# The second projection of a mixture of experts with tokens streamed past the expert's matrix

**Profile.** One profiled execution on the slowest core, in us unless ns is written; L12 is line 12 of the kernel. 1 busy time (PEld: TensorE's weight loads), 2 busy tenths in 40 slices (PEclk: granted clock), 3 DMA queues, 4 the chain that ended last, 5 costly groups with the idle time before them and its releaser, 6 DMA issues.

```text
span 1677.4 us, 23374 instructions
## 1 busy us (share of the span) xinstructions
PE 1344.1 (80%) x8044; PEld 742.2 (44%) x8044; DVE 1048.3 (62%) x3040; ACT 631.0 (38%) x1333; POOL 447.5 (27%) x854
## 2 busy tenths in 40 slices
PE   5999999999999997998249755962667774778897
PEld 2434444444344433656226533732556563553332
DVE  5566666655645522243997997999787883315554
ACT  0355555555545553342023222211334351343222
POOL 2232321000000000002654654665343431002222
PEclk8799999999989997999668866957575665565555
DMA  3000000000000011226042105115020000000000
GB/s 93 14 16 2 15 17 16 1 16 2 5 12 2 1 51 29 75 64 144 1 98 72 51 25 120 51 39 98 14 62 1 7 1 13 7 1 1 1 0 26
DMA packets 63429, 52.95 MB, mean 32 GB/s; under 512 B 6272, under 2 KB 51104, under 8 KB 63152
## 3 DMA queue, kind: packets, MB, share of 16 engines
q1 hardware_dynamic: 55000, 36.38, 9.3%
q10 hardware_dynamic: 8312, 15.09, 3.0%
HBM read 37.23 MB, written 8.39 MB: 27 GB/s over the span
## 4 chain that ended last, share of the span: by engine, by line
DVE 29%; PE 22%; issue 3%; ACT 2%; SPq 2%; DMA 1%; POOL 1%; ACTq 0%; POOLq 0%; DVEq 0%
DVE terms L1065 5%; DVE terms L1070 5%; DVE hist L1073 4%; DVE sums L1068 3%; PE st_bank L1531 3%; PE st_bank L779 2%; PE st_bank L1341 2%; PE st_bank L769 2%; DVE x_sb L835 1%; PE pv_bank L769 1%; SPq L982 1%; PE st_bank L1502 1%; PE smax_bank L1519 1%; DVE o_seq L1110 1%; DVE mx L1417 1%
## 5 line engine op out<-in xcount | busy, mean ns | idle before, releaser
L469 PE MATMUL st_bank<-q_t,k_t 32*128 32x512 f32 (+4 forms) x1152 | 352.4, 571 | 7.0 <-ACT probs L637 5.8
L637 ACT ACTIVATE probs<-st_bank 128x512 f32<-128x512 f32 (+3 forms) x576 | 273.3, 527 | 223.6 <-PE st_bank L469 220.4
L469 PEld LDWEIGHTS st_bank<-q_t,k_t 32*128 32x128 f32 (+1 forms) x1152 | 120.8, 181 | 181.0 <-ACT probs L637 121.7
L449 PE MATMUL smax_bank<-k_t,q_t 32*128 32x512 f32 (+3 forms) x490 | 181.7, 577 | 6.6 <-DMA k_t<-qk_f 5.8
L662 POOL TENSOR_SCALAR sdev<-meanvar 128x4 f32<-128x4 f32 x24 | 5.7, 236 | 528.1 <-DVE meanvar L539 528.1
L449 PE MATMUL mix_bank<-k_t,q_t 32*128 32x512 f32 (+3 forms) x270 | 141.1, 603 | 0.0
L489 PE MATMUL pv_bank<-probs,v_aug 128*32 128x512 f32 (+4 forms) x1152 | 135.3, 542 | 2.6 <-ACT heads_T L649 1.8
L449 PE MATMUL st_bank<-k_t,q_t 32*128 32x512 f32 (+3 forms) x264 | 135.6, 595 | 0.1
L779 PEld LDWEIGHTS st_bank<-down,hidden 128*128 128x128 f32 x1024 | 122.3, 197 | 18.6 <-issue 11.8
L779 PE MATMUL st_bank<-down,hidden 128*128 128x128 f32 x1024 | 122.7, 280 | 4.6 <-DVE x_sb L835 4.6
L579 DVE TENSOR_REDUCE mx<-smax_bank 128x1 f32<-128x512 f32 x127 | 84.1, 686 | 48.1 <-PE smax_bank L449 24.3
(11 more groups left out here) (354 smaller groups left out, 2681.9 us busy)
## 6 DMA issues: line engine op xcount, KB each, us to landing
seqs<-scr_seq SPq DMA_DIRECT2D x40, 256.0 KB, 7.1
up<-in_up ACTq DMA_DIRECT2D x28, 256.0 KB, 2.9
down<-in_down ACTq DMA_DIRECT2D x28, 256.0 KB, 3.2
scr_seq<-dense SPq DMA_DIRECT2D x24, 256.0 KB, 2.3
q_t<-qk_f SPq DMA_DIRECT2D x32, 64.0 KB, 2.1
k_t<-qk_f SPq DMA_DIRECT2D x16, 73.6 KB, 2.2
x_sb<-in_x SPq DMA_DIRECT2D x4, 256.0 KB, 2.7
rope<-in_rope SPq DMA_DIRECT2D x1, 1024.0 KB, 5.9
```

The costliest lines, as they stand in the source:

```text
L449: m = pe.matmul(to[:, 0:w], q_t[at, g, qt * P:(qt + 1) * P], k_t[at, g, 0:w], start=True, stop=True)
L469: pe.matmul(score_banks[u % 3][0:kn, 0:T - q0], k_t[at, g, k0:k0 + kn], q_t[at, g, q0:T], start=True, stop=True).then_inc(a.st, 1)
L637: act.activation(probs[0:kn, q % NPR, k, 0:T - q0], score_banks[u % 3][0:kn, 0:T - q0], ACT.Exp).then_inc(a.ex, 1)
```

**Timings so far.**

| what | value |
|---|---|
| median of 3 runs | 1683.1 us (1680.13 to 1687.48) |
| the profiled execution, its own time | 1679.09 us |
| its span (first to last instruction) | 1677.4 us |
| mean granted TensorE clock | 0.792 of full speed |
| busy share, whole span: TensorE / VectorE / ScalarE / GpSimd | 80% / 62% / 38% / 27% |
| first of the four storing DMAs issued | at 1671.89 us |

**Task.**

```python
scores = sigmoid(xf @ gate_w.T)
_, sel = top_k(scores + expert_bias, 2)                # 2 of 8 experts
top_scores = take_along_axis(scores, sel, -1)
routed_in = xf[token_ids] * scores_sorted[:, None]     # token times its score
h = grouped_mm(bf16(routed_in), bf16(w_up))            # 128 -> 176
h = square(relu(bf16(h)))
routed_out = bf16(grouped_mm(h, bf16(w_down)))         # 176 -> 128
hs = square(relu(xf @ shared_w_up.T))                  # an expert for all tokens, f32
out = routed_out, summed over a token's experts, + hs @ shared_w_down.T
x = x + out
```

**Patch.**

`down` now holds the expert's matrix as the stationary one and streams 512 tokens, in two matmuls instead of eight; its output has the model dimension on the partitions, tokens along the row. The shared expert's second projection is turned in the same way. ScalarE rounds the outputs instead of VectorE, GpSimd sums them in a new tile `y_acc`, and once per chunk TensorE turns the sum back (`pe_back_y`, four transposes), which VectorE adds to `x_sb` (`dve_fin1`). Routing steps move one expert later, VectorE's part of it is split in two halves, and each chunk is stored by a DMA of its own.

```diff
@@ pe_route1
             if part == 0:
+                if c >= 2:
+                    pe.wait_ge(m1.fin, c - 1)
                 pe_norm(pe, c, m1)
@@ pe_ffn1
-            for b in range(B):
-                for k in range(2):
-                    m = pe.matmul(y_bank[0][:, b * P:(b + 1) * P], hs_2[0:HP[k], k, b * P:(b + 1) * P], sdown[0:HP[k], k, :],
-                                  start=(k == 0), stop=(k == 1))
+            for k in range(2):
+                m = pe.matmul(y_bank[0], sdown[0:HP[k], k, :], hs_2[0:HP[k], k, :], start=(k == 0), stop=(k == 1))
             m.then_inc(m1.sdown, 1)
...
-                for b in range(B):
-                    for k in range(2):
-                        m = pe.matmul(y_bank[(e + 1) % 2][:, b * P:(b + 1) * P], h2_bf[0:HP[k], e % 2, k, b * P:(b + 1) * P],
-                                      down1[0:HP[k], k, e, :], start=(k == 0), stop=(k == 1))
+                for k in range(2):
+                    m = pe.matmul(y_bank[(e + 1) % 2], down1[0:HP[k], k, e, :], h2_bf[0:HP[k], e % 2, k, :],
+                                  start=(k == 0), stop=(k == 1))
                 m.then_inc(m1.y, 1)
...
                 if e >= 1:
                     down(e - 1)
-                if e in (2, 3, 6) and c + 1 < NT:
-                    pe_route1(pe, c + 1, (2, 3, 6).index(e))
+                if e == 1 and c:
+                    pe_back_y(pe, c - 1)
+                if e in (3, 4, 7) and c + 1 < NT:
+                    pe_route1(pe, c + 1, (3, 4, 7).index(e))
             down(E1 - 1)
...
+        def pe_back_y(pe, c):
+            pe.wait_ge(m1.res, E1 * (c + 1))
+            for b in range(B):
+                m = pe.transpose(mix[:, b * P:(b + 1) * P], y_acc[:, c % 2, b * P:(b + 1) * P], ident[:, :])
+            m.then_inc(m1.back, 1)
@@ dve_route1: steps up to top1_f are half 0, the rest is half 1
-        def dve_route1(dve, c):
+        def dve_route1(dve, c, half):
...
@@ dve_ffn1
-            dve.wait_ge(m1.sdown, c + 1)
-            dve.tensor_tensor(x_sb[:, :, c, :], x_sb[:, :, c, :], y_bank[0].rearrange("p (b d) -> p b d", b=B), ALU.add).then_inc(m1.y_sb, 1)
             for e in range(E1):
...
-                if e >= 2:
-                    round_y(dve, c, e - 2)
...
-                if e == 5 and c + 1 < NT:
-                    dve_route1(dve, c + 1)
+                if e == 2 and c:
+                    dve_fin1(dve, c - 1)
+                if e in (5, 6) and c + 1 < NT:
+                    dve_route1(dve, c + 1, e - 5)
             square(dve, E1 * c + E1 - 1)
-            for e in range(E1 - 2, E1):
-                round_y(dve, c, e)
-
-        def round_y(dve, c, e):
+
+        def dve_fin1(dve, c):
+            dve.wait_ge(m1.back, c + 1)
+            dve.tensor_tensor(x_sb[:, :, c, :], x_sb[:, :, c, :], mix.rearrange("p (b d) -> p b d", b=B), ALU.add).then_inc(m1.fin, 1)
+
+        def act_round_y(act, c, e):
             n = E1 * c + e
-            dve.wait_ge(m1.y, n + 1)
+            act.wait_ge(m1.y, n + 1)
             if n >= 2:
-                dve.wait_ge(m1.res, n - 1)
-            dve.tensor_copy(y1[:, n % 2, :, :], y_bank[(e + 1) % 2].rearrange("p (b d) -> p b d", b=B)).then_inc(m1.y_sb, 1)
+                act.wait_ge(m1.res, n - 1)
+            act.activation(y1[:, n % 2, :], y_bank[(e + 1) % 2], ACT.Copy).then_inc(m1.y_sb, 1)
@@ pool_ffn1
-                pool.tensor_tensor(x_sb[:, :, c, :], x_sb[:, :, c, :], y1[:, n % 2, :, :], ALU.add).then_inc(m1.res, 1)
+                pool.tensor_tensor(y_acc[:, c % 2, :], y_acc[:, c % 2, :], y1[:, n % 2, :], ALU.add).then_inc(m1.res, 1)
@@ act_ffn1
+            act.wait_ge(m1.sdown, c + 1)
+            if c >= 2:
+                act.wait_ge(m1.back, c - 1)
+            act.activation(y_acc[:, c % 2, :], y_bank[0], ACT.Copy).then_inc(m1.y_sb, 1)
             for e in range(E1):
...
                     act.activation(hr_bf[0:HP[k], e % 2, k, :], ring[2 * (e % 2) + k][0:HP[k], :], ACT.Relu).then_inc(m1.relu, 1)
-                if e in (2, 3, 6) and c + 1 < NT:
-                    act_route1(act, c + 1, (2, 3, 6).index(e))
+                if e:
+                    act_round_y(act, c, e - 1)
+                if e in (3, 4, 7) and c + 1 < NT:
+                    act_route1(act, c + 1, (3, 4, 7).index(e))
+            act_round_y(act, c, E1 - 1)
@@ the store, and the ends of two engines' programs
-            sp.wait_ge(m1.res, NT * E1)
-            for b in range(B):
-                sp.dma_start(out[b].rearrange("(c p) d -> p c d", p=P), x_sb[:, b, :, :]).then_inc(s_out, 16)
-            sp.wait_ge(s_out, 16 * B)
+            for c in range(NT):
+                sp.wait_ge(m1.fin, c + 1)
+                sp.dma_start(out[:, c * P:(c + 1) * P, :].rearrange("b p d -> p b d"), x_sb[:, :, c, :]).then_inc(s_out, 16)
+            sp.wait_ge(s_out, 16 * NT)
...
+            pe_back_y(pe, NT - 1)
...
+            dve_fin1(dve, NT - 1)
```

More of the change, by code:

```diff
@@ L266, in decoder @@
         hs_2 = sm("hs_2", [P, 2, T])
-        y1 = sm("y1", [P, 2, B, D], BF16)
+        y1 = sm("y1", [P, 2, T], BF16)
+        y_acc = sm("y_acc", [P, 2, T])
         ffn1.close()
@@ L1465, in decoder @@
         m1 = signals("ffn1", "init load cast logits sig bias top idx idxf sa sb sel wgt wsplit wtr wT pick rin up relu sq "
-                     "sup srelu ssq sdown y y_sb res", at=norm_turn("m"))
+                     "sup srelu ssq sdown y y_sb res back fin", at=norm_turn("m"))
         ffn1_loads = [(gate1_w[:, :], "gate1_w"), (bias1[:, :, :], "bias1"), (up1_f[:, :, :], "up1"), (down1_f[:, 0, :, :], "down1_a"),
@@ L1541, in pe_ffn1 @@
                     down(e - 1)
-                if e in (2, 3, 6) and c + 1 < NT:
-                    pe_route1(pe, c + 1, (2, 3, 6).index(e))
+                if e == 1 and c:
+                    pe_back_y(pe, c - 1)
+                if e in (3, 4, 7) and c + 1 < NT:
+                    pe_route1(pe, c + 1, (3, 4, 7).index(e))
             down(E1 - 1)
-        def dve_route1(dve, c):
-            dve.wait_ge(m1.sig, c + 1)
-            dve.tensor_tensor(biased1[:, :, :], scores1[:, :, :], bias1[:, :, :], ALU.add).then_inc(m1.bias, 1)
-            dve.wait_ge(m1.bias, c + 1)
+        def pe_back_y(pe, c):
+            pe.wait_ge(m1.res, E1 * (c + 1))
@@ L1550, in dve_route1 @@
             for b in range(B):
-                dve.max(top1_v[:, b, :], biased1[:, b, :]).then_inc(m1.top, 1)
-            for b in range(B):
[L1553 to L1567, removed]
+                m = pe.transpose(mix[:, b * P:(b + 1) * P], y_acc[:, c % 2, b * P:(b + 1) * P], ident[:, :])
@@ new lines, in pe_back_y @@
+            m.then_inc(m1.back, 1)
+        def dve_route1(dve, c, half):
+            if half == 0:
+                dve.wait_ge(m1.sig, c + 1)
+                dve.tensor_tensor(biased1[:, :, :], scores1[:, :, :], bias1[:, :, :], ALU.add).then_inc(m1.bias, 1)
+                dve.wait_ge(m1.bias, c + 1)
+                for b in range(B):
+                    dve.max(top1_v[:, b, :], biased1[:, b, :]).then_inc(m1.top, 1)
+                for b in range(B):
+                    dve.wait_ge(m1.top, per(c, B, b + 1))
+                    dve.max_index(top1_i[:, b, :], top1_v[:, b, :], biased1[:, b, :]).then_inc(m1.idx, 1)
+                dve.wait_ge(m1.idx, per(c, B, B))
+                dve.tensor_copy(top1_f[:, :, :], top1_i[:, :, :]).then_inc(m1.idxf, 1)
+            else:
+                dve.wait_ge(m1.idxf, c + 1)
+                for b in range(B):
+                    dve.tensor_scalar(sel_a[:, b, :], places1[:, :], top1_f[:, b, 0:1], None, ALU.is_equal).then_inc(m1.sa, 1)
+                    dve.tensor_scalar(sel_b[:, b, :], places1[:, :], top1_f[:, b, 1:2], None, ALU.is_equal).then_inc(m1.sb, 1)
+                dve.wait_ge(m1.sa, per(c, B, B))
+                dve.wait_ge(m1.sb, per(c, B, B))
+                dve.tensor_tensor(sel_s[:, :, :], sel_a[:, :, :], sel_b[:, :, :], ALU.add).then_inc(m1.sel, 1)
+                dve.wait_ge(m1.sel, c + 1)
+                dve.tensor_tensor(wgt1[:, :, :], sel_s[:, :, :], scores1[:, :, :], ALU.mult).then_inc(m1.wgt, 1)
+                dve.wait_ge(m1.wgt, c + 1)
+                split(dve, [wgt_parts[:, :, k, :] for k in range(3)], wgt_r[:, :, :], wgt1[:, :, :], m1.wsplit, c)
@@ L2105, in _ @@
             dve_norm(dve, 0, m1, chunk(0))
-            dve_route1(dve, 0)
+            dve_route1(dve, 0, 0)
+            dve_route1(dve, 0, 1)
             dve_out1_center(dve, 3)
```

**Outcome.** Faster: a run takes 1.6% less time than it did.

| what | before | after |
|---|---|---|
| median | 1681.62 us (1679.44 to 1687.48, 4 runs) | 1655.87 us (1655.25 to 1656.69, 4 runs) |
| ratio | | 0.9842, 95% interval 0.9815 to 0.9868 |
| profiled execution, its own time and its span | 1679.09 us, 1677.4 us | 1656.69 us, 1655.0 us |
| last stage starts (first matmul of the shared expert) | 1498.43 us | 1502.40 us |
| last stage, from there to the end of the span | 178.97 us | 152.60 us |

The kernel is 25.75 us faster. The last stage alone is 26.4 us shorter; the part ahead of it, where the two programs are the same, took 4 us longer in this execution, and in the traces of all six kernels here it takes 1496 to 1522 us.

A forecast was written before the change was run, and what follows sets the result against it. The prediction took TensorE at a granted clock of 0.50 to bound the last stage. Savings of 21.4 + 11.8 + 1.7 - 3.1 + 1 = 33 us gave 1650 us, range 1638 to 1657.

The forecast's parts named there:

- second projection, 32 experts: Last stage, each expert: two 512-column matmuls priced at 1.09 us, 0.67 less per expert, 21.4 us over 32.
- stall of TensorE at the routing, three chunks: Last stage, next chunk's routing: 5.25 us lost per stall in three chunks; splitting VectorE's work wins back about 11.8 us.
- shared expert's second projection, four chunks: Last stage, shared expert: its second projection goes from 4.31 to 3.89 us, saving 1.7 us in four chunks.
- turning back, three chunks: Last stage: four turnings back per chunk add 1.04 us each, 3.1 us before the last chunk ends.
- end of the kernel behind the last matmul of an expert: Kernel end: turning and last addition lengthen the path, storing three chunks earlier shortens it; about 1 us less, an estimate.
- the price of the long form: Experts' second projection: priced at 1.09 us, like the first projection, which already issues two 512-column matmuls.
- the halves would leave 1.3 us of stall: Next chunk's routing on VectorE, in two halves beside one expert each: 1.3 us of stall estimated left, in the longer half.
- The way to a slower kernel: Experts: ScalarE's rounding waits and holds back the next ReLU, experts at about 4.3 us, about 1700 us; slower given 0.03.
- denser streaming: Last stage: denser TensorE streaming might lift the clock above 0.50, taking the time to about 1632 us.

**Why the prediction was right in its total and wrong in two of its terms.**

The forecast was 1650 us, 33 less than before; measured were 1655.87, 25.75 less (ratio 0.9842, 0.9815 to 0.9868), 1.1 us inside the upper end of its range, 1638 to 1657. The main cause of the outcome is the experts' second projection, which runs as two matmuls of 512 columns instead of eight of 128, with two weight loads instead of eight: 1.08 us instead of 1.76, 21.8 over 32 experts. With only that put back into eight pieces the kernel took 1667.37 us in the median, 11.5 more; it is not 21.8 because the longer experts hide 7.0 us of a stall at the routing, as that run's waits show. Second comes the shared expert's second projection, 8.4 us by the traces; with only that put back the kernel took 1664.5 us, 8.6 more. The terms, by the two traces of before and after, in the last stage, the one that was changed:

| term | forecast | measured |
|---|---|---|
| second projection, 32 experts | -21.4 | -21.8 (0.68 each) |
| stall of TensorE at the routing, three chunks | -11.8 | +2.3 (5.6 to 7.9) |
| shared expert's second projection, four chunks | -1.7 | -8.4 (17.98 to 9.55) |
| start of a chunk's first expert behind it | 0 | -0.7 |
| turning back, three chunks | +3.1 | +3.1 |
| end of the kernel behind the last matmul of an expert | -1 | -1.0 (7.5 to 6.5) |
| sum | -33 | -26.5; the stage: -26.4 |

The terms close to 0.1 us. The rounding moved to ScalarE and the four separate stores were not put back by themselves, so what each of them is worth alone is open.

- **Right: the price of the long form, two matmuls of 512 columns.** It was taken from the first projection of the same expert, which already streams 512 columns twice at the same clock: 1.09 forecast, 1.08 measured.
- **Wrong: "TensorE, done at 1617.20, starts the next expert only at 1622.45: 5.25 us lost".** This priced the stall at the routing of the next chunk from two rows of the chain of waits. The chain of waits shows one path through several engines. Between the two rows it followed VectorE, and TensorE's work in that time was not on it. TensorE's own waits show that it ran three more steps and lost 1.87 us, 5.6 in three chunks, so 11.8 were never there to win. VectorE's routing in two halves, put alone into the kernel before, made it no faster (1.0035, 0.9996 to 1.0075).
- **Wrong: that the halves would leave 1.3 us of stall.** They left 2.6. Two small VectorE steps per chunk, about 0.2 us when alone, took about 1.1 us, because each met a GpSimd addition of 1.15 us. With the two additions cut to one column, the steps fell to 0.2 us and the stall to 0.73, below the 1.3 forecast. Which steps meet an addition is a matter of timing. Before, it ran beside the search for the maxima, which it did not hold up. With the halves and the longer experts, in the kernel before as in the changed one, one step per chunk was held up, and with the short experts two.
- **Wrong in size: the shared expert's second projection, "from 4.31 to the 3.89 of the first one".** The two rows stood at different clocks: the 3.89 at 0.50, the first half of the 4.31 at 1.00. At the same clock the pieces cost 5.84 us and the long form 4.04 at the lower level; at or near the upper level the long form takes 2.15. Over its four chunks the stretch ran at a mean clock of 0.68 to 0.74 before and of 0.75 to 0.98 after. With the pieces put back alone, the stage grew by 9.0 us.
- **Half of one error was made up by the other**: 14.1 us too much for the routing, 7.4 too little for the shared expert and what follows it. Without the second error the kernel would have come to about 1663 us, outside the range; that the total lies inside it is partly luck.
- **The way to a slower kernel did not open.** ScalarE took on the rounding with 13.63 of 24.60 us busy, and behind the first two of a chunk TensorE waits for an expert's operands only at the routing, and once for 0.4 us. Nor did denser streaming lift the clock in the experts: it stayed at 0.50.

What decides whether the clock rises behind the shared expert's first projection is open: the same matmuls were followed by 0.98 in one chunk and by 0.50 in another. One pattern stands in the traces. In the three kernels where TensorE stood still for 1.87 to 2.78 us at the routing ahead of it, the clock rose in the shared expert of all nine chunks that follow a routing; in the three where that stall was 0.29 to 1.38 us, in three of nine, and each of the other six had a second projection at 0.50 throughout. That the stall sets it is not shown: each kernel has one trace, and no run was made for it. It matters for the reading: the runs that shortened the stall also lost time at the lower clock.

**What to carry to other kernels.**

A stall is read from the waiting engine's own idle time, not from the gap between two of its rows on the chain of waits, which may follow another engine while this one works on. In this kernel each short piece of a matmul came with a weight load of its own (0.105 us), whichever operand was held, so count the loads; and price a new form by a row at the same granted clock. When one engine becomes faster, look at what now runs at the same time on VectorE and GpSimd.

**What the runs showed of the hardware.**

- Small VectorE steps are held up by a GpSimd addition with operands in the on-chip memory until it ends: 1.0 to 1.2 us instead of about 0.2, for a comparison with a scalar on 8 elements as for an addition or a cast on 32. The search for maxima (four steps in 0.37 us) ran beside such an addition without delay. The Trainium skill, page "SBUF — State Buffer", section "SBUF: two separate sides", describes this as an exclusive lock that VectorE instructions with two such inputs or in a two-port mode share with GpSimd, held for the whole instruction; the traces agree that such a step ends with the addition, and the run with two additions cut to one column shows it, but they do not show which of the two kinds these steps are.
- Sixteen float32 records of 128 columns take 5.84 us at the clock of 0.50, 0.36 each; at 1.00 they follow each other at 0.21 (ten in 2.08 us, ahead of the clock's fall in the last chunk of the kernel before). Four of 512 columns take 4.04 at 0.50 and 2.15 at 0.98, 1.01 and 0.54 each. So both forms gain from the clock, the short one a factor of 1.7, the long one 1.9.
- Removing a stall gave back time elsewhere: with two additions per chunk cut to one column, TensorE's idle time at the routing fell from 2.6 us to 0.73, and the clock no longer rose in the shared expert of two of the four chunks, whose second projection took 1.7 to 1.9 us more in each. That the one caused the other was not shown.
